# Patch-end counts of all batches in one pass, and a decay matrix from an exponential, in a fused decoder layer

## What was changed

The ends of all batches are counted in the filling: each end is split into a high part (token / 16) and a low part (token % 16), both are written as one-hot rows, and three products sum them for all batches at once. VectorE picks each batch's block, limits and scans it, and TensorE adds the ends of the earlier rows. The counts go to HBM and come back spread over 112 partitions, in front of the experts' first weight loads on the same queue. In a slot VectorE forms the lag between the count and the patch (`lag`, `age`), and ScalarE takes exp(-DT * age + log gain) and scales it; TensorE has no part in it any more. Behind the slots: the threshold counts take one product after the waits where there were two (and a third in front), the list product starts after half of its input, the first token transposes wait for each half of a gather, the first hidden product waits for the high part of the tokens alone, and the bias is multiplied by the routing weight ahead of time, so that one VectorE instruction ends each result.

```diff
-    logp = np.float32(-1e-3)
-    dt = -np.log(-np.expm1(logp))
-    decay, gain = np.exp(-dt).astype(np.float64), np.exp(logp).astype(np.float64)
-    lag = t[:, None] - t[None, :]
-    depool = np.where(lag >= 0, gain * decay ** np.maximum(lag, 0), 0.0)
...
-        "iota_t": np.broadcast_to(t, (PC, T)),
-        "depool": depool,
+        "iota_r": np.broadcast_to(np.arange(RD), (PC, RD)),
+        "own_b": p[:T, None] // TA == np.arange(B)[None, :],
+        "before_a": (p[:T, None] // TA == p[None, :T] // TA) & (p[:T, None] < p[None, :T]),
...
+            sp.wait_ge(ends_ready, 1)
+            sp.dma_start(ends_d, ends_at[:]).then_inc(st_ends, 16)
+            sp.wait_ge(st_ends, 16)
+            sp.dma_start(ends[:].rearrange("p b t -> p (b t)"), bcast(ends_d.rearrange("a r -> (a r)"), T)).then_inc(ld_ends, 16)
             for s in range(EU):
                 sp.dma_start(w1s[:, s], w1_e[s]).then_inc(ld_w1[s], 16)
                 sp.dma_start(w2s[:, s], w2_e[s]).then_inc(ld_w2[s], 16)
...
-            def copy_dep(k, j):
-                p = j % 2
+            def decay_rows(k, j):
+
                 if has(k - 1):
-                    act.wait_ge(dep_full, k)
+                    act.wait_ge(age_ready, k)
+                    act.activation(fade[:], age[:, (j + 1) % 2, :], ACT.Exp, scale=-DT, bias=const("log_gain")[0:T]).then_inc(fade_ready, 1)
+                    act.wait_ge(fade_ready, k)
                     act.wait_ge(cxr_ready, k)
-                    act.activation(dep[0:T, (j + 1) % 2, :], tp[1][0:T, 0:T], ACT.Copy, scale=cxr[:, (j + 3) % STEP:(j + 3) % STEP + 1]).then_inc(dep_ready, 1)
-
-            def sign_ends(k, j):
-                p = j % 2
-                if has(k):
-                    act.wait_ge(ends_full, k + 1)
-                    act.activation(is_end[:], tp[0][0:T, 0:T], ACT.Sign).then_inc(ends_read, 1)
+                    need(act, xa_full, k - 1)
+                    act.activation(dep[0:T, (j + 1) % 2, :], fade[:], ACT.Copy, scale=cxr[:, (j + 3) % STEP:(j + 3) % STEP + 1]).then_inc(dep_ready, 1)
...
-            def decay_rows(k, j):
-                if has(k - 1):
-                    need(pe, plug_ready, k)
-                    need(pe, kT_ready, at_most_all(k + 1))
-                    need(pe, x2nT_ready, k - 2)
-                    pe.matmul(tp[1][0:T, 0:T], const("depool"), plug[:, (j + 1) % 2, :], start=True, stop=True).then_inc(dep_full, 1)
-
-            def patch_marks(k, j):
-                if has(k):
-                    need(pe, hit_ready, k + 1)
-                    need(pe, xnT_ready, at_most_all(k + 3))
-                    need(pe, x1nT_ready, k - 1)
-                    for c in range(PCH):
-                        last = pe.matmul(tp[0][0:T, 0:T], ones_b[0:PC, 0:T], hit[:, j, c, :], start=(c == 0), stop=(c == PCH - 1))
-                    last.then_inc(ends_full, 1)
+            def count_patch_ends():
+
+                pe.wait_ge(xnT_ready, 3)
+                pe.wait_ge(hit_ready, 1)
+                for c in range(PCH):
+                    last = pe.matmul(tp[0][0:T, 0:B * RD], is_high[:, c].rearrange("p b a -> p (b a)"),
+                                     is_low[:, c].rearrange("p b r -> p (b r)"), start=(c == 0), stop=(c == PCH - 1))
+                last.then_inc(ends_full, 1)
+
+            def ends_in_front():
+
+                pe.wait_ge(row_ready, 1)
+                pe.matmul(tp[0][0:T, B * RD:B * RD + 1], before_ab[:], ends_row[:, RD - 1:RD], start=True, stop=True).then_inc(offset_full, 1)
...
                 scores(0, 0, 1)
+                count_patch_ends()
                 key_sum(0, 0, 1)
+                ends_in_front()
...
-                    got = mm[r % 2]
+                    got = mm[(n * ROUNDS + r) % 2]
+                    need(pe, gain_ready, n * ROUNDS + r - 1)
+                    pe.matmul(got[:, 0:CAND], same_b[:], own_share[:], start=True, stop=False)
+                    pe.wait_ge(count_a_ready, n * ROUNDS + r + 1)
                     pe.wait_ge(count_ready, n * ROUNDS + r + 1)
-                    pe.matmul(got[:, 0:DV], same_b[:], count[:], start=True, stop=True)
-                    pe.matmul(got[:, DV:CAND], same_b[:], half_t[:], start=True, stop=False, skip_group_check=True)
-                    pe.wait_ge(count_a_ready, n * ROUNDS + r + 1)
-                    pe.matmul(got[:, DV:CAND], minus_half_b[:], count_a[:], start=False, stop=True, skip_group_check=True).then_inc(count_full, 1)
+                    pe.matmul(got[:, 0:CAND], same_b[:], count[:], start=False, stop=True).then_inc(count_full, 1)
                     keep_clock(4)
...
-            pe.wait_ge(tok_ready, 1)
             for b in range(B):
+                if b % (B // 2) == 0:
+                    pe.wait_ge(tok_ready, b // (B // 2) + 1)
...
-                pe.wait_ge(ld_xg[s], (e - s) * (32 // EU) + 32)
-                for c in range(KD):
-                    for h in range(2):
+                for h in range(2):
+                    pe.wait_ge(ld_xg[s][h], (e - s) * (16 // EU) + 16)
+                    for c in range(KD):
                         last = pe.transpose(tp[s][:, (c * 2 + h) * T:(c * 2 + h + 1) * T], xg[:, s, h, c * 128:(c + 1) * 128], ident[0:T, 0:T])
                 last.then_inc(xt_full, 1)
                 if isinstance(e, int) and e == 0:
-                    keep_clock(4)
+                    keep_clock(1)
 
             def hidden(e, s):
-                pe.wait_ge(x_lo_ready, e + 1)
+                pe.wait_ge(x_hi_ready, e + 1)
...
                         pe.matmul(got, w1_hi[:, s, d, f], x_hi[:, s, t], start=(d == 0), stop=False)
-                        pe.matmul(got, w1_hi[:, s, d, f], x_lo[:, s, t], start=False, stop=False)
-                        last = pe.matmul(got, w1_lo[:, s, d, f], x_hi[:, s, t], start=False, stop=(d == KD - 1))
+                        pe.matmul(got, w1_lo[:, s, d, f], x_hi[:, s, t], start=False, stop=False)
+                    if c == 0:
+                        pe.wait_ge(x_lo_ready, e + 1)
+                    for d in range(KD):
+                        last = pe.matmul(got, w1_hi[:, s, d, f], x_lo[:, s, d * CAP:(d + 1) * CAP], start=False, stop=(d == KD - 1))
...
-            def hits_of(b, j):
-
-                dve.tensor_tensor(hit[:, j], const("iota_t").rearrange("p (c t) -> p c t", c=1).to_broadcast([PC, PCH, T]),
-                                  place[:, 2].rearrange("p (b c) -> p b c", c=PCH)[:, b, :].rearrange("p (c a) -> p c a", a=1).to_broadcast([PC, PCH, T]),
-                                  ALU.is_equal).then_inc(hit_ready, 1)
+            def ends_of_patches():
+
+                link(dve.tensor_scalar(end_slot[:].rearrange("p (c b) -> p c b", c=PCH), place[:, 2].rearrange("p (b c) -> p c b", c=PCH), FAR, -FAR, ALU.min, ALU.max))
+                dve.tensor_scalar(end_high[:], end_slot[:], 4, None, ALU.arith_shift_right)
+                dve.tensor_scalar(end_low[:], end_slot[:], RD - 1, None, ALU.bitwise_and).then_inc(digits_ready, 1)
+                dve.wait_ge(digits_ready, 1)
+
+                def one_hot(dst, digit_of, n):
+                    return dve.tensor_tensor(dst.rearrange("p c b n -> p (c b) n"), digit_of[:].rearrange("p (m n) -> p m n", n=1).to_broadcast([PC, PCH * B, n]),
+                                             const("iota_r")[:, 0:n].rearrange("p (m n) -> p m n", m=1).to_broadcast([PC, PCH * B, n]), ALU.is_equal)
+
+                one_hot(is_high[:], end_high, TA)
+                one_hot(is_low[:], end_low, RD).then_inc(hit_ready, 1)
+                dve.tensor_copy(before_ab[:], const("before_a"))
+
+            def ends_in_rows():
+
+                dve.wait_ge(ends_full, 1)
+                dve.tensor_tensor(own_hits[:], tp[0][0:T, 0:B * RD].rearrange("p (b r) -> p b r", b=B),
+                                  const("own_b").rearrange("p (b r) -> p b r", r=1).to_broadcast([T, B, RD]), ALU.mult).then_inc(own_hits_ready, 1)
+                dve.wait_ge(own_hits_ready, 1)
+                dve.tensor_reduce(hit_count[:], own_hits[:].rearrange("p b r -> p r b"), AX.X, ALU.add).then_inc(hit_count_ready, 1)
+                dve.wait_ge(hit_count_ready, 1)
+                dve.tensor_scalar(is_end[:], hit_count[:], 1.0, None, ALU.min).then_inc(is_end_ready, 1)
+                dve.wait_ge(is_end_ready, 1)
+                dve.tensor_tensor_scan(ends_row[:], const("ones")[0:T, 0:RD], is_end[:], 0.0, ALU.mult, ALU.add).then_inc(row_ready, 1)
+
+            def ends_before_tokens():
+
+                dve.wait_ge(row_ready, 1)
+                dve.wait_ge(offset_full, 1)
+                dve.tensor_tensor(ends_at[:], ends_row[:], tp[0][0:T, B * RD:B * RD + 1].to_broadcast([T, RD]), ALU.add).then_inc(ends_ready, 1)
...
-            def count_ends(k, j):
+            def ages(k, j):
+
                 if has(k):
-                    dve.wait_ge(ends_read, k + 1)
```

(110 more changed lines are left out.)

42 lines of the change are left out of this document (12 added, 30 removed).

## What the kernel has to compute

```python
def _hnet_depool(h, h_patch_full, patch_lens):
    bidx = jnp.cumsum(patch_lens, axis=1) - 1
    boundary_mask = boundary_mask.at[jnp.arange(bsz)[:, None], bidx].set(1)
    dt = (-jnp.log(-jnp.expm1(logp))).astype(h_patch.dtype)      # logp = -1e-3
    x = h_patch / dt[..., None]
    a = jnp.exp(dt[:, :, None] * A[None, None, :])               # A = -1
    u = (dt * bcoef)[:, :, None, None] * x4                      # bcoef = exp(logp)
    _, s = jax.lax.associative_scan(comb, (a_b, u), axis=1)      # s_t = a s_{t-1} + u_t
    plug = jnp.clip(jnp.cumsum(boundary_mask, axis=1) - 1, 0, plen - 1)
    return depool[jnp.arange(bsz)[:, None], plug] + h
...
route_prob = jax.nn.softmax(xf @ Ws + bs, axis=-1).T
route_vals, routes = jax.lax.top_k(route_prob, k)                # k = 224 of 1792
h = jax.nn.gelu(jnp.einsum('ekd,edf->ekf', xf[routes], W1) + b1[:, None, :])
out = (jnp.einsum('ekf,efd->ekd', h, W2) + b2[:, None, :]) * route_vals[..., None]
final = jnp.zeros((N, D), dtype=x.dtype).at[routes.reshape(-1)].add(out.reshape(-1, D))
```

## The kernel as it stood

| | us |
|---|---|
| median of the timed runs | 331.78 (331.75 to 332.21) |
| the profiled execution | 331.95 |
| its span in the trace | 330.0 |
| busy: PE 292.1, DVE 257.2, ACT 202.7, POOL 154.6 | |

### One profiled run, no edit

One profiled execution on the slowest core, in us unless ns is written; L12 is line 12 of the kernel. 1 busy time (PEld: TensorE's weight loads), 2 busy tenths in 40 slices (PEclk: granted clock), 3 DMA queues, 4 the chain that ended last, 5 costly groups with the idle time before them and its releaser, 6 DMA issues.

```text
span 330.0 us, 7371 instructions
## 1 busy us (share of the span) xinstructions
PE 292.1 (89%) x2397; PEld 221.0 (67%) x2401; DVE 257.2 (78%) x681; ACT 202.7 (61%) x532; POOL 154.6 (47%) x232
## 2 busy tenths in 40 slices
PE   3976889999999999999988865767999999999992
PEld 3545556766667666767666521224899999999992
DVE  1797879999999999999886558784597788778860
ACT  2362456666676666766555356640879877977860
POOL 5560535566555675556543300004534854665143
PEclk9997999999999999999999989799999999999999
DMA  7999301012210121110101010001168777977222
GB/s 226 270 284 374 93 18 55 11 51 56 59 56 17 39 56 56 57 55 18 47 28 30 29 44 2 0 1 38 50 201 238 208 247 199 262 181 269 38 28 28
DMA packets 23447, 33.18 MB, mean 101 GB/s; under 512 B 2440, under 2 KB 18572, under 8 KB 23308
## 3 DMA queue, kind: packets, MB, share of 16 engines
q1 hardware_dynamic: 20572, 29.08, 28.9%
q0 software_dynamic: 2848, 3.75, 6.4%
HBM read 27.26 MB, written 5.56 MB: 99 GB/s over the span
## 4 chain that ended last, share of the span: by engine, by line
PE 75%; DVE 15%; issue 4%; POOL 2%; DMA 2%; ACT 1%; POOLq 1%; DVEq 0%
PE mm L808 7%; PE mm L875 7%; PE tp L722 5%; PE mm L1049 4%; PE sc_all L1035 4%; PE sc_all L1037 4%; PE sc_all L1036 4%; PE sc_all L781 4%; PE mm L1050 4%; PE mm L1051 4%; PE sc_all L821 4%; PE mm L855 4%; PE mm L846 3%; PE mm L884 3%; DVE hits L1375 3%
## 5 line engine op out<-in xcount | busy, mean ns | idle before, releaser
L509 POOL DMA_INDIRECT out<-yo,idx x16 | 33.2, 2078 | 41.0 <-DVE yo L1468 38.9
L427 POOL TENSOR_SCALAR spread<-mv 112x1 f32<-112x1 f32 x48 | 14.6, 304 | 63.3 <-DVE mv L1132 61.4
L493 POOL DMA_INDIRECT xg<-rows,idx x16 | 19.9, 1241 | 42.4 <-DVE idx L1437 36.7
L1049 PE MATMUL mm<-w_hi,h_hi 128*112 128x256 f32 x128 | 36.5, 285 | 0.0
L1050 PE MATMUL mm<-w_lo,h_hi 128*112 128x256 f32 x128 | 35.8, 279 | 0.0
L1051 PE MATMUL mm<-w_hi,h_lo 128*112 128x256 f32 x128 | 35.8, 279 | 0.0
L1035 PE MATMUL sc_all<-x_hi,w_hi 128*128 128x224 f32 x128 | 35.1, 275 | 0.4 <-DVE x_lo L1447 0.4
L1036 PE MATMUL sc_all<-x_lo,w_hi 128*128 128x224 f32 x128 | 35.1, 275 | 0.0
L1037 PE MATMUL sc_all<-x_hi,w_lo 128*128 128x224 f32 x128 | 35.1, 274 | 0.0
L1222 DVE TENSOR_TENSOR sm<-sc_all,tab 112x896 f32<-112x896 f32 x32 | 33.5, 1082 | 0.9 <-PE sc_all L821 0.8
L1460 DVE TENSOR_TENSOR h_lo<-h_raw,h_hi 128x448 fp32r<-128x448 f32 x32 | 20.0, 625 | 17.7 <-ACT h_hi L697 17.6
(11 more groups left out here) (194 smaller groups left out, 796.8 us busy)
## 6 DMA issues: line engine op xcount, KB each, us to landing
w1s<-w SPq DMA_DIRECT2D x8, 1024.0 KB, 6.8
w2s<-w SPq DMA_DIRECT2D x8, 1024.0 KB, 5.6
cx<-ctx_patches SPq DMA_DIRECT2D x16, 224.0 KB, 2.9
rows<-xr SPq DMA_DIRECT2D x16, 115.5 KB, 1.9
out<-xs SPq DMA_DIRECT2D x16, 112.0 KB, 2.5
xs<-x SPq DMA_DIRECT2D x3, 448.0 KB, 8.2
b2r<-b SPq DMA_DIRECT2D x1, 896.0 KB, 11.9
wqkv<-wqkvT SPq DMA_DIRECT2D x1, 768.0 KB, 4.8
```

What stands on the lines that cost most here:

```text
L509: pool.indirect_dma_start(out_rows, bass.IndirectOffsetOnAxis(ap=idx[:, h, e:e + 1], axis=0), yo[:, e % EU, h, :], None, compute_op=ALU.ad ...
L1049: pe.matmul(got, h_hi[:, c, t], w2_hi[:, s, c, :], start=(c == 0), stop=False)
```

## Timing with the edit

The edit cost 0.77% of the run time.

The changed kernel takes 335.55 us, the median of eight runs (333.24 to 336.52); the kernel before, timed beside it, takes 332.45 us. The ratio is 1.0077, with a 95% interval of 1.0046 to 1.0108: it is slower by about 0.8% (the two medians alone give 1.009). A run more than 1.5% above the fastest of its kernel counts as slow and is left out of the ratios. The profiled execution took 335.54 us, with a span of 333.7 us where it was 330.0.

| mark | before | after | difference |
|---|---|---|---|
| first context product (slot 1) | 42.94 | 46.06 | +3.12 |
| scores, slot 13 | 159.77 | 162.35 | +2.58 |
| scores, slot 15 | 175.58 | 177.73 | +2.15 |
| first counts of the selection | 194.34 | 199.46 | +5.12 |
| list building (`is_q`) | 219.50 | 224.64 | +5.14 |

The account below looks back on a forecast made before the run. The prediction took TensorE's fixed order to bound the slots, VectorE close behind, and VectorE to bound the filling. It summed 331.8 - 6.8 + 2.3 - 2.1, printed as 324.6, and said 325.2 us, range 321.5 to 328.8.

Parts of the forecast that it names:

- 6.8 us saved in the slots: Loop slots: without decay and mark products and hit, 0.45 us less a slot over 15 slots, 6.8 us.
- the cost of the filling: Filling, netted with slot 1: counting lengthens VectorE's chain there; together plus 2.3 us.
- the gain behind the slots: Behind the slots: earlier first hidden product 0.5 us, other small steps about 1.6 us; 2.1 us less in the sum.
- such a second bound: Slots: L808 also waits for the xnT copy, ending at 106.34, so TensorE's share alone could bring only about 0.3 us.
- VectorE's and ScalarE's exchange: Slots: lag and age replace scan and comparison at about the same cost; ScalarE swaps a sign for an exponential.
- 1.9 us for the work ahead of the masking: Filling, VectorE: three integer steps, two one-hots and a copy replace one hit of 0.51, about 1.9 us more.
- 1.4 for the work between masking and key product: Filling, behind the first masking: picking, reducing, limiting and scanning the counts take about 1.4 us.
- 1.1 back in slot 1: Slot 1: a chain of age, exponential and scale is about 1.1 us shorter than sign, scan and comparison.
- the 0.5 predicted: First expert: the first hidden product no longer waits for the low part of the tokens, 0.5 us less.
- The ten rounds: Selection behind the slots: ten shorter rounds, with half gather, half list and joined last result, give about 1.6 us.
- The feared way to be slower: Slot 1 and loop: late counts, weights colliding with context loads, VectorE or ScalarE holding the slot: 333.5 us; slower 0.05.

## Review

### Why the prediction was wrong

The prediction said 325.2 us (321.5 to 328.8), with 0.92 on faster; the kernel takes 335.55. Of its three terms the one that carried it, 6.8 us saved in the slots, was wrong; the cost of the filling and the gain behind the slots were too favourable by 0.8 and 0.7 us. Its sum also has a slip: 331.8 - 6.8 + 2.3 - 2.1 is 325.2, not the 324.6 printed, so that the step down to 325.2 took nothing off for slots that keep less.

**The main cause.** The change takes four products a slot out of TensorE's program and adds a counting pass to the filling. The products weren't what the slots waited for, and the counting was on the path: the first context product, in slot 1, came 3.1 us later. With the counting left out the kernel took 331.07 us instead of 335.55. The slots gave back 0.05 us each: ten took 100.21 us where they took 100.69. Up to the scores of slot 15, 0.97 us came back in all, where 6.8 had been forecast. In the profiled execution 3.0 us more were lost behind that, in the last slots, where the granted clock was low, and 1.4 were given back behind the selection: 3.1 - 1.0 + 3.0 - 1.4 = 3.7 us, by which the span grew.

**The slots: the step that failed.** The prediction argued that TensorE's fixed order bounds a slot, and that 0.41 us less in it, with VectorE relieved of its hit comparison, brings 0.45 us a slot, 6.8 us in all. TensorE's rows did lose that time, but the next thing it needs, the normalised x1 for its second transpose, comes from a chain that starts at the output projection: addition, statistics and aggregate on VectorE, two steps on GpSimd, the normalisation on VectorE. From the output projection to the scores it was 4.32 us before and 4.31 after. Nor did VectorE's relief help: without the hit comparison it waited 0.28 us for the scores before it could mask them. The removed products stood inside that stretch, in the chain's shadow. Three runs show it. With the chain cut, so that x1 no longer waits for its own factors, the changed kernel's slot fell from 10.02 to 9.68 us. With the same cut in the old kernel it fell from 10.07 to 9.94. And with products of the old size put back into the changed kernel, ten slots took 100.24 us, as without them. The prediction did look for such a second bound, and named one at the wrong place: the copy of xnT, which the query projection needs. The trace of before had the answer: TensorE's weight load for the second transpose waited 0.22 us for the normalised x1. On an engine busy for 111.0 of 112 us, this small wait marked a chain as long as the engine's own work.

**VectorE's and ScalarE's exchange.** That the new VectorE instructions cost no more than the old ones held: VectorE is busy 4.0 us less in the 112 us of the loop. ScalarE is 4.5 us busier there, with waits left over. Neither moved the slot.

**The filling.** The prediction had 2.3 us for filling and slot 1 together (its parts add to 2.2); 3.12 were measured. The parts on VectorE were well sized: 1.9 us for the work ahead of the masking (from the last step of the patch places to the masking it was 0.76 us and is 2.32, 1.56 more), 1.4 for the work between masking and key product (2.00 and 3.37 us, 1.37 more), and 1.1 back in slot 1 (1.0 was given back: the scores of slot 1 are 4.13 us later, the context product 3.12). Missed were two consequences on TensorE. The product for the rows in front stands ahead of the values product and waits for the counting: TensorE was idle for 1.12 us before it, and the values started 2.79 us later, of which 0.91 came from the later masking. And the granted clock was 0.50 from 28 to 36 us (the old kernel had 0.57 from 28 to 32 and 1.00 behind it); the output projection took 1.91 us instead of 1.03. This part varies from run to run: the kernel with products put back in every slot has the same filling, had 0.65 from 32 to 36 us, took 1.03 us for that projection and came to slot 1's context product 0.78 us sooner. The profiled changed kernel also reached this stretch 0.65 us sooner than the old one, which hid part of the cost. That this is the change's doing isn't shown: VectorE's first rotation (`rot_a`) started at 10.79 us in it, against 11.58 in the old kernel, but in four more traces whose code is the same up to there it started anywhere from 10.87 to 11.83.

In the trace the two one-hots, of 336 and 768 elements, took 0.51 and 0.95 us. The Trainium skill, page "VectorE: DVE Perf Modes", section "The TRN2 errata", has (N + 151) / 0.96 ns for a float32 addition of two tensors of N elements. An estimate from it for these comparisons, with int32 digits and a bf16 result, is 0.51 and 0.96 us: the trace agrees.

**Behind the slots.** 2.1 us were predicted; the traces of before and after show 1.44, and those steps put into the old kernel alone made it 0.8 us faster (ratio 0.9976, 0.9962 to 0.9990). The first hidden product starts 0.66 us sooner after the high part of the tokens (`x_hi`), near the 0.5 predicted. The ten rounds gave nothing: from the first counts to the list it is 25.16 us before and 25.18 after, because the two products that were dropped had fitted into the wait for ScalarE's counts: from the start of the counts to VectorE's reading of their sum it is 1.56 us in both.

**The clock of the last slots.** It wasn't in the prediction at all. In the profiled execution of the changed kernel the granted clock was 0.50 from 181 to 185 us, that is, the lower of its two levels, 1.2 GHz, where the old kernel had the full clock. Ahead of the scores of the two slots before, TensorE had waited 0.72 us each, where the old kernel ran its decay and mark products. With such products put back in the last slots alone, the trace had the full clock there and the context product of slot 15 started at 185.04 us instead of 187.88. The times were less plain: 334.41 us against 335.55, with ratios whose intervals overlap; in the trace a dip came at the first expert instead. Of three traces without such products in the last slots, two have the dip there (the changed kernel and the one without the counting); of five with them, old or put back, none. That the missing products bring it on is likely and not shown. Nor does the mean clock of a run price a dip by itself. Without the counting, two runs near 0.98 took 327.4 and 328.0 us, and seven at 0.961 took 330.4 to 331.5. The changed kernel went from 333.24 us at 0.967 to 336.52 at 0.942. But the old kernel, in 19 runs, took 331.40 us at 0.965 and 332.41 at 0.982. In its trace the dips stand in the filling and in the selection, and none in the slots.

The Trainium skill, page "TensorE: Matmul & The Clock Gate", Part 1, states that the gate watches how busy TensorE has been, and that its watching runs free of the kernel's start, so that the same kernel changes its clock at different points from run to run. The runs agree with the last of this: the kernel without the counting ran at mean clocks of 0.961 to 0.981. They don't show the reason.

**The feared way to be slower** was another: that the counts come back from HBM too late and the weight loads behind them collide with the loop's. The read back of the counts was issued at 33.70 us, landed 4.6 us later, and was first used at 44.59, so that nothing waited for it. With a round trip kept and the counting dropped, slot 1 was 1.5 us earlier than in the old kernel. What was feared in the end, a slot of the old length, did come, but through the x1 chain and not through VectorE, ScalarE or the loads.

### What to carry to other kernels

An engine that is 99% busy isn't the bound if a chain through other engines comes back to it just in time. Before pricing work that leaves it, measure from the instruction that starts such a chain to the one that ends it, and look for small waits in that stretch: the gain is no more than the room up to the chain. Here the pass that replaced work in every slot was paid on the chain of the filling (3.12 us), while the work that it replaced had been nearly free. Its small products shouldn't stand ahead of other ready work in TensorE's order. And work taken out of waits may also take away what TensorE was doing while its clock was full; these runs don't settle it, so count it as a risk.

### What the runs showed that I had not expected

With four products a slot of no use the changed kernel was faster: 332.90 us instead of 335.55, with ratios to the kernel before of 1.0028 (1.0009 to 1.0048) and 1.0077 (1.0046 to 1.0108), whose intervals just touch. Their own time in the loop was nil (100.24 and 100.21 us for ten slots), and in the traces 0.78 us of the difference was there before slot 2. The dips of the clock moved rather than vanished: the last slots, the selection, or the first expert had one, and a dip in the last slots was worth 2.8 us in the pair of traces that agree up to there.
